# A three-part layer on one core: ones multiplied by TensorE as attention opens, the output copied by two queues, and two moves at the opening of each scan

## What was changed

In the opening block of attention TensorE waits until VectorE has written the tile `mask` (ones, with a zero in every 17th column) and then multiplies 128 of its columns seven times with one broadcast column of ones, 512 columns wide, into a bank that is used later; then it goes on to its wait for the constants. The output copy is issued by SyncE (groups 0 and 2) and by ScalarE (groups 1 and 3). In each pass GpSimd waits for all of VectorE's inverse instead of its first half before it forms the keys of step 1, and ScalarE signals `s_O` for the first time after its last `compact`, before its last four `back` copies, instead of after them.

```diff
-        def copy_out(sp):
-            for g in range(GROUPS):
+        def copy_out(eng, part):
+            for g in range(part, GROUPS, 2):
                 rows = slice(g * TOKENS // GROUPS, (g + 1) * TOKENS // GROUPS)
-                sp.dma_start(out[rows, :].rearrange("(p i) d -> p (i d)", p=P),
+                eng.dma_start(out[rows, :].rearrange("(p i) d -> p (i d)", p=P),
                              x2[rows, :].rearrange("(p i) d -> p (i d)", p=P)).then_inc(s_copy, 16)
-            sp.wait_ge(s_copy, 16 * GROUPS)
+            if part == 0:
+                eng.wait_ge(s_copy, 16 * GROUPS)
...
-                finish(sp)
+                finish(sp, 0)
...
             step(SLOTS - 1, 0, last=True)
+            if finish is not None:
+                for b in range(2):
+                    act.wait_ge(s_out[b], 16 * (PAIRS + 1 - b))
+                finish(act, 1)
...
-            dve.memset(mask[:, :].rearrange("p (u s) -> p u s", s=GS)[:, :, 0:1], 0.0)
+            dve.memset(mask[:, :].rearrange("p (u s) -> p u s", s=GS)[:, :, 0:1], 0.0).then_inc(s_init, 1)
...
+                def spin(a, b):
+                    pe.matmul(psum[7][:, :], a, b.to_broadcast([P, 512]), start=True, stop=True)
+
                 if setup is not None:
+                    pe.wait_ge(setup.s_init, 2)
+                    for n in range(7):
+                        spin(env["mask"][:, 1:1 + P], env["mask"][:, 1:2])
                     pe.wait_ge(setup.s_const, 16)
...
             steps.open_gpsimd(pool, 0)
-            pool.wait_ge(s_inv, SMALL + FORMED[0][-1])
+            pool.wait_ge(s_inv, SMALL + FORMED[0][-1] + FORMED[1][-1])
             steps.open_gpsimd(pool, 1)
...
             compact(slice(CT + CT // 2, SUB), slice(0, CT), x_sum[1])
+            act.wait_ge(s_tc, 4)
+            steps.open_scalar(act)
             for n in range(8, 12):
                 back(n)
             act.wait_ge(s_bke, 12)
...
-    def scalar(act):
+    def open_scalar(act):
         for f in range(2):
             act.sem_inc(s_O[f], 1)
 
+    def scalar(act):
         def stage(u, b, first):
```

More of the change, by code:

```diff
@@ L1101 @@
     s_const: object
+    s_init: object
     s_w: object
@@ L1197, in setup_vector_end @@
             Routing.start(dve, table, lasting)
-        setup = Setup(setup_sync, setup_scalar, setup_vector, setup_vector_end, s_const, s_w, loads)
+        setup = Setup(setup_sync, setup_scalar, setup_vector, setup_vector_end, s_const, s_init, s_w, loads)
         env = locals()
@@ L2250 @@
     tensor: object
+    open_scalar: object
     scalar: object
@@ L2453, in vector @@
             dve.wait_ge(s_stat, NT)
-    return Scan(sync, open_gpsimd, gpsimd, tensor, scalar, vector)
+    return Scan(sync, open_gpsimd, gpsimd, tensor, open_scalar, scalar, vector)
 def pool_dma_semaphores(nc, ctx, tag):
```

## The computation

```python
x = x + 0.5 * ffn(layernorm(x))   # 8 experts, top 2 by a softmax router, gated (silu) MLP 256 -> 512 -> 256
x = x + attn(layernorm(x))        # 8 heads of 32
x = x + 0.5 * ffn(layernorm(x))   # the same weights

def attn(x):                      # a delta-rule recurrence
    q, k, v = silu(x @ Wq), silu(x @ Wk), silu(x @ Wv)
    log_f = log_sigmoid(x @ Wf1 @ Wf2)
    beta = 2 * sigmoid(x @ Wbeta)
    k = l2norm(k)                 # by head
    # for each token t, state S of 32 x 32 by head and batch:
    #   S = exp(log_f) * S - beta * k (k exp(log_f)) S   (as two interleaved half steps)
    #   S = S + k v^T ;  o_t = q S
    y = headnorm(o * sigmoid(x @ Wog1 @ Wog2)) * norm_w
    return y @ Wo
```

## The kernel as it stood

| what | value |
|---|---|
| time, median of 3 runs | 1901.42 us (1901.41 to 1907.58) |
| the profiled execution: its own time, its span | 1891.56 us, 1889.7 us |
| granted TensorE clock, mean over the span | 0.925 |
| busy: TensorE, VectorE, ScalarE, GpSimd | 85%, 60%, 41%, 40% |
| first feed-forward part | up to about 491 us |
| attention: opening block, then four passes | about 491 to 542, then to about 1457 us |
| second feed-forward part | about 1457 to 1872 us |
| SyncE's four issues of the output copy | begin at 1873.93 us, take 2.54 us together |
| the core's 16 DMA engines from 1872 to 1889 us | 81% busy, 254 GB/s |

### One profiled run, no edit

The page is one execution under the profiler, slowest core; times in us unless marked ns, Lnnn a source line. Parts: engine busy times, 40 slices in busy tenths (PEclk is TensorE's granted clock), DMA queues, the critical chain, the costliest instruction groups (busy, mean ns, idle before and its releaser), DMA issues. The chain is left out here.

```text
span 1889.7 us, 69215 instructions
## 1 busy us (share of the span) xinstructions
PE 1597.0 (85%) x26524; PEld 1309.4 (69%) x26525; DVE 1127.1 (60%) x3424; ACT 775.5 (41%) x1805; POOL 754.5 (40%) x944
## 2 busy tenths in 40 slices
PE   5499999999577888778887888877885999999995
PEld 5499999999335565355653656545564999999994
DVE  7547344444366786777777777777865447344442
ACT  2143333333266334573345743456433343333331
POOL 2454422222154651556514555236552124422221
PEclk9999999999779898799987898879988999999998
DMA  9563423232200200001000020000101743333234
GB/s 306 181 177 81 82 47 50 45 50 45 67 4 7 69 22 23 3 7 69 23 23 3 8 68 23 23 2 8 46 23 68 235 105 70 77 64 51 45 50 111
DMA packets 84233, 116.23 MB, mean 62 GB/s; under 512 B 12952, under 2 KB 74464, under 8 KB 82016
## 3 DMA queue, kind: packets, MB, share of 16 engines
q1 hardware_dynamic: 56224, 76.27, 13.2%
q0 software_dynamic: 27360, 37.80, 11.4%
q10 hardware_dynamic: 544, 0.86, 0.2%
HBM read 64.87 MB, written 54.21 MB: 63 GB/s over the span
## 5 line engine op out<-in xcount | busy, mean ns | idle before, releaser
L1059 POOL DMA_INDIRECT x<-ffn_yout,ffn_place x142 | 222.6, 1568 | 531.8 <-DVE ffn_yout L991 447.0
L997 DVE TENSOR_TENSOR ffn_inner<-ffn_inner,ffn_bank 128x512 f32<-128x512 f32 x142 | 97.8, 689 | 353.6 <-PE ffn_bank L871 351.2
L871 PE MATMUL ffn_bank<-ffn_tileT,ffn_gate_now 128*128 128x128 f32 x2272 | 280.0, 277 | 0.0
L871 PE MATMUL ffn_bank<-ffn_tileT,ffn_up_now 128*128 128x128 f32 x2272 | 277.8, 276 | 0.0
L952 ACT ACTIVATE ffn_inner<-ffn_bank 128x512 f32<-128x512 f32 x142 | 84.8, 597 | 459.4 <-PE ffn_bank L871 459.4
L881 PE MATMUL ffn_bank<-ffn_w,ffn_inner 128*128 x1136 | 268.9, 380 | 1.7 <-DVE ffn_yout L991 1.7
L871 PEld LDWEIGHTS ffn_bank<-ffn_tileT,ffn_gate_now 128*128 128x128 f32 x2272 | 268.3, 194 | 0.1
L871 PEld LDWEIGHTS ffn_bank<-ffn_tileT,ffn_up_now 128*128 128x128 f32 x2272 | 266.1, 193 | 0.0
L881 PEld LDWEIGHTS ffn_bank<-ffn_w,ffn_inner 128*128 128x128 f32 x1136 | 205.0, 190 | 24.4 <-issue 2.5
L814 ACT COPY ffn_gate_now<-ffn_w 128x1024 f32 x142 | 148.4, 1045 | 29.5 <-issue 21.9
L814 DVE COPY ffn_up_now<-ffn_w 128x1024 f32 x142 | 99.3, 700 | 54.7 <-issue 43.3
(11 more groups left out here) (570 smaller groups left out, 3222.2 us busy)
## 6 DMA issues: line engine op xcount, KB each, us to landing
ffn_w<-in_w1t_dram SPq DMA_DIRECT2D x16, 1024.0 KB, 5.1
ffn_tile<-xs SPq DMA_DIRECT2D x122, 130.0 KB, 2.1
ffn_w<-in_w2t_dram SPq DMA_DIRECT2D x16, 512.0 KB, 6.1
pass_a_sb<-x SPq DMA_DIRECT2D x24, 256.0 KB, 2.8
ffn_x<-in_x_dram SPq DMA_DIRECT2D x16, 256.0 KB, 5.3
x<-ffn_x SPq DMA_DIRECT2D x16, 256.0 KB, 6.4
x<-pass_a_sb SPq DMA_DIRECT2D x12, 256.0 KB, 2.1
xs<-ffn_empty SPq DMA_DIRECT2D x23, 130.0 KB, 3.0
```

Source lines behind the costliest of these rows:

```text
L871: t = pe.matmul(bank[:, i * P:(i + 1) * P], half_now[half][b][:, k, i * P:(i + 1) * P], rowsT[b][:, k * P:(k + 1) * P], start=(k == 0), st ...
L997: dve.tensor_tensor(inner[b][:, :], inner[b][:, :], p_u[b][:, :], ALU.mult).then_inc(s_act, 1)
L1059: pool.indirect_dma_start(total, bass.IndirectOffsetOnAxis(ap=place[b][:, 0:1], axis=0), yout[b][:, :], None, compute_op=ALU.add).then_inc ...
```

## Measured

Change in run time: -0.40%.

The changed kernel takes 1895.08 us (median of 17 runs, 1887.63 to 1900.60); the kernel before takes 1900.68 us (17 runs, 1897.25 to 1907.63). The ratio, estimated from all the runs, is 0.9960 with a 95% interval of 0.9947 to 0.9972: 7.6 us faster, 5.3 to 10.1.

The account below looks back on a forecast made before the run. Attention was taken as bound by TensorE, VectorE and ScalarE waiting for one another, the feed-forward parts by TensorE. Terms 2.6 + 1.0 + 3.6 + 1.6 + 0.4 = 9.2 us of 1901.4; predicted 1892.5 us, range 1886 to 1901.

Parts of the forecast that it names:

- the keys of step 1: In VectorE's inverse: without GpSimd's work beside it, stretched additions go, 2.6 us, plus an estimated 1 us for smaller ones.
- ScalarE's earlier signal: At the scan's opening: the second product then waits only for the row copies, 0.9 us in each of four passes, 3.6 us.
- the ones: In the opening block: the clock may rise from 0.50 before the first transposes, shortening products, 0 to 2.7 us, 1.6 likely.
- the second output queue: At the output copy: DMA engines already 81% busy, so it saves part of 2.54 us of issues, 0.4 us.
- the likelier case: For the whole kernel: a time within 0.5%, chance 0.51, against 0.44 for faster and 0.05 for slower.
- that stall: In the slower case, 1904 us, chance 0.05 for slower: first-iteration stalls of TensorE's issue swallow the early start.
- longer first steps of the scan: In the slower case, 1904 us, chance 0.05 for slower: the moved keys stretch the scan's first steps.

## Looking back

### Why the prediction was right in its total and wrong in its parts

The forecast was 1892.5 us, from a sum of 9.2 us (which from 1901.4 gives 1892.2): 3.6 us for forming the keys of step 1 after VectorE's inverse, 3.6 for ScalarE's earlier signal, 1.6 for the ones and 0.4 for the second output queue. Measured: 1895.08 against 1900.68 us, 7.6 us less (5.3 to 10.1), within half a per cent, which the forecast had as the likelier case. The main cause is ScalarE's signal at the opening of the scans: with this early signal alone the kernel is 6.3 us faster (4.0 to 8.6), with the signal and the later keys 8.2 us (5.1 to 11.0), with the ones and the two queues alone not measurably different (1.3 us faster to 3.6 slower). That the total came out near is in part luck: the signal's term was too small by nearly half, those of the ones and the output did not reach the time, and that of the keys cannot be told from nothing beside the signal.

- **The signal: right in kind, its term mis-sized.** The forecast moved the scan's second product 0.9 us ahead in each pass, by the end of ScalarE's row copies. It moved by 0.65 us, 2.6 us in four passes: the copies themselves ended 0.12 us later behind TensorE's last sum (3.49 us instead of 3.37), and the product started 0.15 us behind the copies. What was missing is the larger part. In two of four passes TensorE stalled inside the first step, 1.67 us in the first pass, and the forecast had that stall only as something that might swallow the gain. It went the other way: from the second product to the end of the first step four passes took 17.7 us before and 11.7 to 13.4 us in every kernel with the signal. At the end of the first step the kernels with the signal are 7.8 us ahead of those without (27.0 against 34.8 us from TensorE's last sum, four passes, means of five and three executions), at the end of the scans 6.9 (287.3 against 294.2), and the timed 6.3 us agree.

- **Why the stall shrinks.** It stands where a packet of instructions has just been moved. The DMA rows of the half microsecond from 2.0 us behind the first product, before (queue, kind: packets, MB, share of the engines):

```profile
q8 instruction: 1, 0.02, 12.5%
```

and of the half microsecond from the first product on, in the changed kernel:

```profile
q8 instruction: 1, 0.02, 17.3%
```

  One packet moves at that distance in each, in the first pass; with only the keys moved it is in the half microsecond from 2.5 us behind the first product, with only the signal moved in that from 0.5. The other stalls agree: in the eight profiled executions (before, after and six of variants) TensorE idles for over 1 us inside a group of like products of the scans 36 times, always in the first two of the 16 steps, and each time it goes on 1.2 to 1.6 us behind the end of a packet of that queue. In the third pass the stall of the first step grows with the packet's delay behind the first product: 0.24 and 0.26 us for 0.6 (the changed kernel and the same with narrow products), 0.29 and 0.61 for 1.2 and 1.3 (two executions with only the signal moved), 1.47 for 2.5 (both moves without the ones), and without the signal 1.57 and 1.89 for 2.0 and 2.17 for 2.5. So the early signal mostly lets the load run while TensorE waits the 1.06 us for ScalarE's copies, instead of behind them. That the stall is a wait for this packet is an inference from places and times; no run held the packet back. The Trainium skill, page "Runtime: NRT & Kernel Launch", section "Instruction fetch mechanics", has each engine's sequencer fetch its instructions in blocks of 16 KiB, 256 instructions, while it runs the block before. The traces agree on the size: 54 packets of that queue carry 0.88 MB, 16 KB each, and between two stalls of the changed kernel lie 126 products (9, 32, 32 and 53) with as many weight loads. That page of the Trainium skill calls the cost of a new block mostly hidden; here the stalls behind single packets last up to 2.6 us, and the measurement decides.

- **The keys: right in the inverse, not shown in the time.** GpSimd's work beside VectorE's inverse was to stretch VectorE's additions. The stretched additions of 1.85 us became 0.54 to 0.59 us in every kernel that forms the keys of step 1 after the inverse, and stayed at 1.85 in three of four passes with the signal alone. The second half of the inverse on VectorE fell by 4.4 us in four passes with the keys alone (forecast 3.6), but TensorE's last sum then came 1.2 us later behind it, so that 3.2 us arrive there. Beside the signal they are not seen further on: from the start of that half to the end of the scan the four passes take 358.5 us before, 354.6 with the keys alone, 350.9 and 350.2 with the signal alone, and 350.8 with both moves. The times (8.2 us for both, 6.3 for the signal) leave 1.9 us for the keys, within the intervals. The forecast had named longer first steps of the scan as a risk of the moved keys; where the 3.2 us go is not shown. The addition that was stretched reads two tiles of SBUF; the product ahead of it, with one input in PSUM, where TensorE had written it, took 0.47 or 0.48 us in all four passes before and 0.47 after, beside GpSimd or not:

```profile
879.22 0.82 POOL L2317 TENSOR_TENSOR pass_a_sb<-at_kfk,at_ek 128x128 f32<-128x128 f32 x2
879.49 0.47 DVE L2024 TENSOR_TENSOR pass_a_top<-pass_tm,at_wide 128x320 f32<-128x320 f32 x1
879.89 1.85 DVE L2032 TENSOR_TENSOR pass_pr<-pass_pr,pass_zz 128x384 f32<-128x384 f32 x1
879.99 0.20 POOL L2321 MEMSET pass_ng<- 128x128 f32 x1
```

  By the Trainium skill, page "SBUF — State Buffer", section "SBUF: two separate sides", a VectorE operation with two SBUF inputs and a GpSimd operation that reads SBUF take a shared pair of ports in turn, and the second waits in full. The rows agree in kind: 1.30 us more for the addition, none for the product. The 1.30 us are more than one turn: GpSimd's product under way at the addition's start had 0.15 us left.

- **The ones: the first step right, the sum wrong.** The clock did rise before the transposes, from 0.50 to 1.00, and they took 3.41 us instead of 4.52, 1.1 us of the 1.6 forecast. It does not reach the time: with the ones and the two queues alone the kernel is not measurably different. What the traces show against it is that the seven multiplications are instructions too. They stand ahead of the scan in TensorE's program and move the places where it stalls in the first turn of the loop, by 13 or 14 products: the second step of the first scan took 7.9 to 9.0 us in all three kernels with the added products and 5.0 to 5.5 us in all five executions without; over the four scans it took 27.8 to 29.9 us with them and 24.6 to 26.2 without. With the products 8 columns wide, nearly no work and the transposes back at 4.51 us, that step still took 8.4 us and the kernel 1896.73 us. From TensorE's last sum to the end of the scans the four passes take 290.0 us in the changed kernel and 288.1 us with both moves alone, 296.7 us with the ones and the two queues alone and 293.3 us before: in both pairs more than the 1.1 us is spent there again. With the narrow products it is 288.5 us, 0.4 more than without; these are single executions, and two of one kernel differed by 0.7 us. Only one number of added products was run, and these kernels also have the second output queue, whose issues stand behind the scans in ScalarE's program; that queue alone was not run.

- **The second output queue: nothing.** The forecast gave it 0.4 us for shorter issues. The issues took 1.5 us instead of 2.5, but a transfer took longer to land (median 11.7 us instead of 9.7). From the first issue to the end it was 15.8 us before and 15.9 after; over all profiled executions it was 15.7 to 16.6 us with one queue and 15.9 to 16.4 with two.

What stays open: whether the keys' move adds anything to the signal's gain, and whether the whole gain of the changed kernel could be had with another place or number of the ones; the times of the changed kernel (ratio 0.9960 to the kernel before) and of both moves alone (0.9957) cannot be told apart.

### What to carry to other kernels

Look for the wait that ends last at each seam between two stages: a signal that let TensorE start 1.2 us earlier in each of four passes was worth 6.3 us, by the traces because the first turn of a long loop could load its instructions while the engine waited anyway. GpSimd operations beside a VectorE chain stretched its additions from 0.55 to 1.85 us; behind the chain they did not, but what a chain gains has to be followed to the end, as here it could not be seen in the time. Instructions added to an engine far ahead of a loop can move its stalls, so test an addition also with its work taken away.

### What the runs showed of the hardware that was not expected

TensorE stalled for up to 2.6 us in the middle of a group of like products in the first turn (two steps) of a loop of some 780 products and weight loads, and went on 1.2 to 1.6 us behind the end of a packet of 16 KB on an instruction queue. In later turns no stall was over 1 us: from 680 to 728 us of the changed kernel that queue moved nothing. Fourteen products added some 150 us ahead of the first scan moved the stalls to products that stand 13 or 14 earlier in the loop, at nearly the same places in three kernels. And the granted clock, brought to 1.00 by the ones, stayed there through the 1.9 us between the ones and the first transpose.
